# Two attention layers with instance normalisation: the residual addition of layer 1 put ahead of GpSimd's subtractions, and both normalisations put into ScalarE's period of layer 0

### Which function is being tuned?

```python
def layer(x, ctx, mask, W_in, b_in, W_out, b_out):
    q, k, v = split(ctx.transpose(0, 2, 1) @ W_in.T + b_in, 3)     # (N, T/64, 64, 8 heads, 32)
    scores = einsum('bnqhd,bnkhd->bnhqk', q, k) / sqrt(32) + where(mask_of_keys > 0, 0, -1e9)
    o = einsum('bnhqk,bnkhd->bnqhd', softmax(scores), v).reshape(N, T, C)
    out = (o @ W_out.T + b_out).transpose(0, 2, 1) * mask + x
    mu, var = mean and variance of out over the 2048 times
    return (out - mu) * rsqrt(var + 1e-5)

x = layer(x,  ctx, mask, *weights of layer 0)
x = layer(x,  ctx, mask, *weights of layer 1)
```

### What was edited?

ScalarE's two normalisations of layer 0 (one for each half of the channels) move from the period of layer 1 to that of layer 0: the first between the copies of `softT` and of `o_hi`, the second to where the first of layer 1 stood. The two of layer 1 stay in that period but stand one place later each. GpSimd's addition of layer 1 stands behind `add_x` and ahead of the two subtractions, no longer between them and the two divides. No operation is added, removed or resized.

```diff
             def act_block(i, n=None, norm0=False, norm1=False):
                 def normalise_meanwhile(l, m):
-                    if l == 0 and norm1:
+                    if l == 0 and norm0:
+                        normalise(0, i - 1 - ATT_RING, n - 1, m, norm0_done)
+                    if l == 1 and norm1:
                         normalise(1, i - 1 - RES_RING, n - 1, m, norm1_done)
-                    if l == 1 and norm0:
-                        normalise(0, i - 1 - ATT_RING, n - 1, m, norm0_done)
 
                 for l in range(LAYERS):
                     u = 2 * i + l
                     if exists(u - 1, UNITS):
                         for hf in range(HALVES):
                             store_softT(u - 1, 1 - l, hf)
+                    if l == 0:
+                        normalise_meanwhile(0, 0)
                     if exists(u - 2, UNITS):
                         store_o_hi(u - 2, l)
                     if exists(u + 1, UNITS):
                         store_k(u + 1, 1 - l, 0)
-                    normalise_meanwhile(l, 0)
+                    if l == 0:
+                        normalise_meanwhile(0, 1)
                     if exists(u + 1, UNITS):
                         store_q(u + 1, 1 - l, 0)
                     exponentials(u, l, 0)
                     if exists(u + 1, UNITS):
                         store_k(u + 1, 1 - l, 1)
-                    normalise_meanwhile(l, 1)
+                    if l == 0:
+                        normalise_meanwhile(1, 0)
                     exponentials(u, l, 1)
                     if exists(u + 1, UNITS):
                         store_q(u + 1, 1 - l, 1)
+                    if l == 0:
+                        normalise_meanwhile(1, 1)
+                    if exists(u + 1, UNITS):
                         store_v(u + 1, 0)
                     if l == 0 and exists(i + 1, BLOCKS):
                         split_ctx_hi(i + 1)
...
                     u = 2 * i + l
                     if l == 1 and before:
                         add_x(i - 1, recycled=norm1)
+                    if l == 1 and norm0:
+                        add_residual(i - 1 - ATT_RING)
                     for hf in range(HALVES):
                         shift(u, l, hf)
-                    if l == 1 and norm0:
-                        add_residual(i - 1 - ATT_RING)
                     for hf in range(HALVES):
                         divide(u, l, hf)
```

### Where does the old version spend its time?

The page is one execution under the profiler, slowest core; times in us unless marked ns, Lnnn a source line. Parts: engine busy times, 40 slices in busy tenths (PEclk is TensorE's granted clock), DMA queues, the critical chain, the costliest instruction groups (busy, mean ns, idle before and its releaser), DMA issues.

```text
span 2134.8 us, 104092 instructions
## 1 busy us (share of the span) xinstructions
PE 2026.2 (95%) x44544; PEld 1742.0 (82%) x44544; DVE 1564.5 (73%) x2002; ACT 1364.7 (64%) x1849; POOL 1442.8 (68%) x744
## 2 busy tenths in 40 slices
PE   7899999999999999999999999999999999999983
PEld 6788888888888888888888888888888888888862
DVE  3667777777777777777777777777777777777766
ACT  4556666666666666666666666666666666666653
POOL 4556677676676676676676676676676676676663
PEclk9999999999999999999999999999999999999996
DMA  3233233333333333333333333333333333333323
GB/s 112 64 92 92 75 91 111 93 104 109 92 106 107 91 108 106 91 110 105 92 111 105 91 111 100 96 111 103 94 111 101 95 111 97 99 111 96 100 76 109
DMA packets 246430, 212.31 MB, mean 99 GB/s; under 512 B 48768, under 2 KB 180352, under 8 KB 246400
## 3 DMA queue, kind: packets, MB, share of 16 engines
q1 hardware_dynamic: 246400, 211.88, 34.1%
HBM read 111.16 MB, written 33.55 MB: 68 GB/s over the span
## 4 chain that ended last, share of the span: by engine, by line
PE 65%; POOL 16%; ACT 10%; issue 5%; DVE 2%; POOLq 1%; DMA 0%; ACTq 0%; SPq 0%; DVEq 0%
PE proj L271 23%; PE scores L271 18%; POOL soft L761 10%; PE scores L334 9%; PE att L377 9%; POOL res L778 6%; ACT res L478 4%; PE proj L355 4%; ACT soft L465 2%; ACT k L439 2%; PE att L355 2%; ACT q L446 1%; POOLq L778 0%; DVE res L620 0%; POOLq L825 0%
## 5 line engine op out<-in xcount | busy, mean ns | idle before, releaser
L755 POOL TENSOR_TENSOR soft<-soft,top 128x1024 f32<-128x1024 f32 x256 | 487.8, 1905 | 463.7 <-DVE top L597 463.7
L761 POOL TENSOR_TENSOR soft<-soft,inv_total 128x1024 f32<-128x1024 f32 x256 | 485.4, 1906 | 89.1 <-DVE inv_total L605 89.0
L589 DVE TENSOR_TENSOR soft<-scores,key_neg 128x1024 f32<-128x1024 f32 x256 | 312.3, 1220 | 215.6 <-PE scores L334 206.5
L601 DVE TENSOR_REDUCE total<-soft 128x16 f32<-128x1024 f32 x256 | 312.3, 1220 | 87.9 <-ACT soft L465 81.6
L271 PE MATMUL proj<-ctx_hi,w_in_lo 128*128 128x512 f32 x1024 | 340.2, 413 | 11.2 <-DVE w_in_lo L685 10.7
L461 ACT ACTIVATE softT<-att 128x1024 f32<-128x1024 f32 x128 | 131.3, 1026 | 307.6 <-PE att L355 307.5
L271 PE MATMUL proj<-ctx_hi,w_in_hi 128*128 128x512 f32 x1024 | 323.9, 397 | 0.0
L472 ACT ACTIVATE o_hi<-att,bias_in 128x512 fp32r<-128x512 f32 x256 | 162.1, 684 | 251.3 <-PE att L377 251.3
L271 PE MATMUL proj<-ctx_lo,w_in_hi 128*128 128x512 f32 x1024 | 322.7, 396 | 0.0
L597 DVE TENSOR_REDUCE top<-soft 128x16 f32<-128x1024 f32 x256 | 312.4, 1220 | 8.7
L465 ACT ACTIVATE soft<-soft 128x1024 f32<-128x1024 f32 x256 | 269.8, 1054 | 5.9 <-POOL soft L755 5.3
(11 more groups left out here) (47 smaller groups left out, 3536.1 us busy)
## 6 DMA issues: line engine op xcount, KB each, us to landing
v<-v_new SPq DMA_DIRECT2D x512, 128.0 KB, 2.4
ctx_raw<-ctx_dram SPq DMA_DIRECT2D x64, 512.0 KB, 5.6
mask<-mask_dram SPq DMA_DIRECT2D x128, 256.0 KB, 3.4
x_raw<-x_dram SPq DMA_DIRECT2D x64, 512.0 KB, 4.1
out_dram<-res SPq DMA_DIRECT2D x64, 512.0 KB, 2.7
key_mask<-mask_dram SPq DMA_DIRECT2D x128, 64.0 KB, 2.7
res<-w_in_t_dram SPq DMA_DIRECT2D x2, 768.0 KB, 5.9
res<-w_out_t_dram SPq DMA_DIRECT2D x2, 256.0 KB, 4.6
```

The source lines that it names most:

```text
L589: nc.vector.tensor_tensor(soft[l][:, hf].rearrange("p r c g k -> p r (c g k)"), scores[:, :, hf * cols:(hf + 1) * cols], key_neg[:, hf].re ...
L601: nc.vector.reduce_sum(total[:, l, hf, :], per_softmax(soft[l][:, hf]), AX.X).then_inc(totalled, 1)
L755: nc.gpsimd.tensor_tensor(per_softmax(soft[l][:, hf]), per_softmax(soft[l][:, hf]), top[:, l, hf, :].unsqueeze(2).to_broadcast([P, SOFTMAX ...
L761: nc.gpsimd.tensor_tensor(per_softmax(soft[l][:, hf]), per_softmax(soft[l][:, hf]), inv_total[:, l, hf, :].unsqueeze(2).to_broadcast([P, S ...
```

### What were the times without the change?

| | before |
|---|---|
| time, median of 3 runs | 2138.86 us (2138.31 to 2139.26) |
| time of the profiled execution, its span | 2136.94 us, 2134.8 us |
| TensorE matmul, busy | 2026.2 us (95%) |
| VectorE, busy | 1564.5 us (73%) |
| GpSimd, busy | 1442.8 us (68%) |
| ScalarE, busy | 1364.7 us (64%) |
| mean granted TensorE clock, share of full speed | 0.985 |

### What happened to the run time?

Change in run time: -1.6%.

| | before | after |
|---|---|---|
| time, median | 2138.59 us | 2102.91 us (2102.39 to 2105.71, 4 runs) |
| ratio, 95% interval | | 0.9839 (0.9822 to 0.9856) |
| span of the profiled execution | 2134.8 us | 2100.6 us |
| mean granted TensorE clock | 0.985 | 0.987 |

The time before is the median of its runs beside those of after. The changed kernel is 35.7 us faster. Its lines from ScalarE's loop on are numbered 7 higher (`divide` is L768, `add_residual` L785, `inverse_std` L793 and L797).

The account below looks back on a forecast made before the run. The prediction took TensorE, busy 95% of the span, to set the pace, with one wait per block for GpSimd's divide. It summed 2139 - 47 + 18 = 2110 us, range 2094 to 2128.

Parts of the forecast that it names:

- the forecast's 0.8 us: TensorE's wait for GpSimd's divide in layer 1's period: 59 blocks at 0.8 us would go, 47 us gained.
- the batch ends: First block of a batch: o_hi and key copies move about 1.1 us, TensorE waits; 1.2 us at 15 ends, 18 us back.
- the addition's new place: GpSimd, layer 1: addition taken out from between subtractions and divides; divides end about 1.9 us earlier, before TensorE wants them.
- The way to slower that the forecast named: GpSimd: add_x waits for the later layer 1 store, divides end no earlier; about 2155 us, chance of slower 0.08.
- the 137 that were expected: Rival, addition in front, normalisations in layer 1's period: divides 2.4 us later, about 2275 us; no chance given.

### Why the prediction came out right, and which step of it was not

**The main cause.** In the kernel before, TensorE stood still once in a block, in the period of layer 1, until GpSimd had divided: 60 waits, 43.2 us, and 0.88 us of period each (16.52 against 15.64 us). GpSimd was late there since it waited 0.87 us for ScalarE's normalisation of layer 0 and then added for 2.41 us before it divided. With the normalisations done in the period of layer 0, the first of these is gone, and so are the waits: 2 are left, 3.3 us. That gave about 50 us (57 x 0.88). It was forecast as 47 us, 59 blocks at 0.8 us: the recorded idle time, 0.67 to 0.72 us, is less than the period loses, and the forecast's 0.8 us was still a little small.

**What was given back.** The forecast took 18 us off for the batch ends: the first normalisation of a new batch would wait for the scale and hold up the `o_hi` copies and the key copy behind it. The trace shows just that, in 14 batches and not 15: 14 waits of TensorE for the key copy, 14.0 us, and periods of 16.90 instead of 15.64 us, 17.6 us together. With the normalisations of these blocks one place later the waits vanish, these periods fall to 15.67 us, and the time falls from 2102.9 to 2090.4 us.

**The sum.** 50 - 18 + 2 (the end of the program, which the forecast left out and no run explains) is what the spans show, 34.2 us; the medians say 35.7 us. The forecast was 2110 us, the time 2102.9 us, inside its range.

**The step that was wrong: what earned the gain.** The forecast took it from the addition's new place, in front of the subtractions, by which the divides would come 1.9 us earlier. They did come 2.0 us earlier, but TensorE had use for 0.88 us of that alone, and the place was not needed for it: with the addition put back between subtractions and divides, and the normalisations left where the change puts them, the kernel took 2104.0 us against 2102.9 us, with intervals that all but coincide (0.9841 and 0.9839 of the kernel before). The wait offered 0.87 us, TensorE lacked 0.88 us by its periods, and the divides then ended 0.3 us before the transposes, only just early enough; the addition's new place brought that to 1.4 us, a margin and no time. It works the other way as well: with half of the addition left out (layer 1's attention then reaches only half of the channels) and its wait kept, the period of layer 1 fell as far, to 15.66 us, and the kernel took 2082.9 us, without a loss at the batch ends. So two links of that chain, on two engines, were each enough for the 50 us, and taking off more than the gap brought nothing further there. The forecast's number came out in part by luck: the gap caps the gain whichever link closes it, so the sum was nearly right although it credited the wrong one. It had both numbers in its rows and did not compare them with the gap one by one.

**Nor is the addition's place a change that could stand alone.** With the addition in front and the normalisations still in the period of layer 1, both behind the first key copy, the kernel took 2401.7 us: addition and subtractions then wait for ScalarE, 3.55 us in the block looked at.

**The way to slower that the forecast named.** It said that the store of the normalised layer 1 block could land too late for `add_x`, so that the divides end late, and put that case at 2155 us. In the change `add_x` starts straight behind the context split and never waits for a store. Where the last normalisation was put one more place back in the first block of each batch, `add_x` did wait, 14 times and 4.8 us in all, and the period behind grew by 0.3 us. But the way on is not the divides: a late subtraction makes VectorE's first sum late, and the second `o_lo` stands behind that sum, and TensorE needs it for the output matrix before it needs the divides. In the kernel where the addition moved without the normalisations, this wait was 187.5 us in 61 times; for the divides before the second half of the transposes it stayed at 3.3 us. So the forecast named the wrong wait for that case; its 2155 us was not put to a test.

The Trainium skill, in "Perfetto Trace Analysis", section "Optimization Strategy", advises to find the gaps on the engine that is being optimised and to make what they wait for start sooner or complete faster. The trace agrees: the gap that cost TensorE 0.88 us of the period, 57 times, was some 50 us, and it closed both when what the addition waits for started sooner (2104.0 us) and when the addition took half as long (2082.9 us).

### What carries over to other kernels?

Where an engine waits d us at the end of a chain, list what each link of the chain could give, and compare each with d: links that each give d are alternatives, and one change, the cheaper, is enough. See also how much it leaves over: here one link alone ended the divides 0.3 us ahead, both together 1.4 us. A move that empties one engine's crowded period puts its work behind other waits; look at the first round after each rare event (a new batch, a new scale), where the data that it needs is at its latest. When a step is moved ahead of a chain, look for the first reader of every result behind it on each engine in order, not only for the one that was late before.

### What did the runs show of the hardware?

In the kernel where the addition moved without the normalisations, a wait of 3.01 us on TensorE cost 5.5 us: the granted clock was 1.00 before it and 0.52, the lower level (1.2 GHz) for nearly all of the stretch, in the 7 us in which the wait ended and twelve matmuls ran, a pair of which took 1.05 instead of 0.63 us. Waits of up to 1.2 us, in the changed kernel, left it at 1.00 (500 to 2000 us of its trace). A wait of about 3 us did not bring it down each time: 55 of 58 blocks ran these matmuls slower, 27 of them by 2.5 us and 28 by 1.4 to 1.6 us, and in three the clock stayed at 1.00 through a wait as long (2.98 us before 1539.34, for one). Why those three differ isn't shown. In all the slower matmuls cost some 106 us, most of the difference between the 264 us that this kernel lost and the 137 that were expected.

The Trainium skill, "TensorE: Matmul & The Clock Gate", Part 1, says that the clock's gate passes half the pulses after the engine has been idle and all of them once it has been busy again. The trace of that block agrees, with 0.52 behind the wait and 1.00 again from 1106 us on; the three blocks that stayed at 1.00 show that not every wait of 3 us does it.
